# Routing weights in two halves of the pairs, and the first expert layers of pair 0 in one row, in a fused embedding, attention and mixture-of-experts kernel

### What does this kernel compute?

```python
def _L0_ffn_ref(x, Wr, W1s, b1s, W2s, b2s, W1p, b1p, W2p, b2p):
    B, S, D, F, E, K = (8, 512, 64, 256, 8, 2)
    gelu = lambda t: jax.nn.gelu(t, approximate=False)
    shared = gelu(x @ W1s + b1s) @ W2s + b2s
    rw = jax.nn.softmax(x @ Wr, axis=-1)
    topw, topi = jax.lax.top_k(rw, K)
    topw = topw / jnp.sum(topw, axis=-1, keepdims=True)
    mask = jnp.sum(jax.nn.one_hot(topi, E, dtype=topw.dtype) * topw[..., None], axis=-2)
    h = gelu(jnp.einsum('bsd,edf->bsef', x, W1p) + b1p)
    priv = jnp.einsum('bsef,efd->bsed', h, W2p) + b2p
    routed = jnp.einsum('bsed,bse->bsd', priv, mask)
    return shared + routed
...
h = h + _L0_attn_ref(_layernorm(h, axis=-1), ...)
h = h + _L0_ffn_ref(_layernorm(h, axis=-1), ...)
```

### What does the change do?

`route` is now called for one half `c` of the pairs (48 rows of a partition, 384 elements) in four parts. The softmax's sum, reciprocal and product before the selection are gone: the largest is found on the shifted logits (where it is zero), and only the two picked exponentials are normalised. Parts 0 and 1 of half 0 come behind VectorE's slot 32 of the attention, part 2 behind slot 33, the rest behind the drain, mixed with those of half 1. Each half has its own exponential on ACT, its own three transposes (into bank 7), two copies and store; the second half is transposed after the second layers of pair 0, and stored ahead of the load for pair 2. The expert buffers start behind `LAST_DOTS` in the arena, over the buffers of keys and squares, so the row copies of POOL and the first layers no longer wait for the whole attention. In pair 0 TensorE runs all nine first layers (with the first half's transposes behind the third), then the second layers of experts 0 to 6.

```diff
+HALF = PAIRS // 2
...
         two = carver(TREE_END)
+        vb = [two([TILES, P]) for _ in range(2)]
+        sum3 = two([2, RUN, N])
+        LAST_DOTS = two.used[0]
         kbd = [two([2 * SLOTS, H, 8]) for _ in range(2)]
         linb = [two([SLOTS, H, 8]) for _ in range(2)]
         vbt = two([SLOTS, H, 8])
-        vb = [two([TILES, P]) for _ in range(2)]
         sq = [[two([2, W]) for _ in range(2)] for _ in range(2)]
-        sum3 = two([2, RUN, N])
...
-        three = carver()
+        three = carver(LAST_DOTS)
+        rt = [[three([3 * HALF, EXPERTS]) for _ in range(4)] + [three([3 * HALF])] for _ in range(2)]
         gate_t = three([2, 2, N])
...
+        def route(dve, ch, c, *parts):
+            shape = [P, 3 * HALF, EXPERTS]
+            x, e, w, first, most = rt[c]
+            m = most.unsqueeze(2).to_broadcast(shape)
+            m3 = most.rearrange("p (g t) -> p g t", g=3).unsqueeze(3).to_broadcast([P, 3, HALF, EXPERTS])
+            x3, e3 = (y.rearrange("p (g t) e -> p g t e", g=3) for y in (x, e))
+            down = countdown[:, :].unsqueeze(1).to_broadcast(shape)
+            logit = router_all.rearrange("p (g t) e -> p g t e", g=3)[:, :, HALF * c:HALF * c + HALF, :]
+            v = nc.vector
+            if 0 in parts:
+                dve.wait_ge(ev("router_out"), HALF * c + HALF)
+                ch.step(v.tensor_reduce(most.rearrange("p (g t) -> p g t", g=3), logit, AX.X, ALU.max))
+                v.tensor_tensor(x3, logit, m3, ALU.subtract).then_inc(once(f"rt_shifted{c}")[0], 1)
+                dve.wait_ge(*once(f"rt_shifted{c}"))
+            if 1 in parts:
+                dve.wait_ge(*once(f"rt_exp{c}"))
+                ch.step(v.scalar_tensor_tensor(w, x, 0.0, down, ALU.is_equal, ALU.mult))
+                ch.step(v.tensor_reduce(most, w, AX.X, ALU.max))
+                ch.step(v.tensor_tensor(first, w, m, ALU.is_equal))
+                ch.step(v.scalar_tensor_tensor(x, first, MASKED, x, ALU.mult, ALU.add))
+            if 2 in parts:
+                ch.step(v.tensor_reduce(most, x, AX.X, ALU.max))
+                ch.step(v.tensor_tensor(w, x, m, ALU.is_equal))
+                ch.step(v.tensor_tensor(w, w, down, ALU.mult))
+                ch.step(v.tensor_reduce(most, w, AX.X, ALU.max))
+                ch.step(v.tensor_tensor(w, w, m, ALU.is_equal))
+                ch.step(v.tensor_tensor(w, w, first, ALU.add))
+            if 3 in parts:
+                ch.step(v.tensor_tensor(e, e, w, ALU.mult))
+                ch.step(v.tensor_reduce(most, e, AX.X, ALU.add))
+                ch.step(v.reciprocal(most, most))
+                v.tensor_tensor(logit, e3, m3, ALU.mult).then_inc(once(f"gated{c}")[0], 1)
+
+        def keep_gates(dve, c):
+            dve.wait_ge(*once(f"gates_turned{c}"))
+            nc.vector.tensor_copy(gate_t[:, c, :, 0:TXT], bank[7][:, 0:2 * P].rearrange("p (b n) -> p b n", b=2))
+            nc.vector.tensor_copy(gate_t[:, c, :, TXT:N], bank[7][:, 2 * P:2 * P + 2 * TOK].rearrange("p (b n) -> p b n", b=2)
+                                  ).then_inc(once(f"gates_copied{c}")[0], 1)
...
         def combine(dve, s, u):
...
+            if isinstance(s, int) and s == 0:
+                keep_gates(dve, 1)
...
+            def store_gates(c):
+                sp.wait_ge(*once(f"gates_copied{c}"))
+                sp.dma_start(gates_dram.rearrange("(c t) e b n -> c (t e) (b n)", c=2)[c],
+                             gate_t[:, c].rearrange("p b n -> p (b n)")).then_inc(ev("gates_stored"), 16)
+                sp.wait_ge(ev("gates_stored"), 16 * c + 16)
+            store_gates(0)
             sp.wait_ge(*once("zeros_ready"))
             def move(s, u):
+                if isinstance(s, int) and s == 1:
+                    store_gates(1)
...
-            pool.wait_ge(ev("hn2_ready"), PAIRS)
-            pool.wait_ge(ev("router_out"), PAIRS)
+            pool.wait_ge(ev("vt_done"), NVT * PAIRS)
+            pool.wait_ge(ev("lg_done"), RUNS * PAIRS)
...
+                    if isinstance(t1, int) and t1 < 2:
+                        pool.wait_ge(ev("hn2_ready"), PAIRS if t1 else 1)
...
+                if isinstance(s, int) and s == PAIRS:
+                    shares(0)
+            def shares(c):
+                act.wait_ge(*once(f"rt_shifted{c}"))
+                nc.scalar.activation(rt[c][1], rt[c][0], ACT.Exp).then_inc(once(f"rt_exp{c}")[0], 1)
             slots(act, -1, 5, PAIRS - 1, PAIRS + 3, 2, attention)
-            act.wait_ge(*once("rt_shifted"))
-            nc.scalar.activation(rt_x, rt_x, ACT.Exp).then_inc(once("rt_exp")[0], 1)
+            shares(1)
...
-            slots(dve, -1, 5, PAIRS - 1, PAIRS + 3, 2, lambda s, u: attention_dve(dve, s, u))
-            route(dve, ch)
+            def attention(s, u):
+                attention_dve(dve, s, u)
+                if isinstance(s, int) and s == PAIRS:
+                    dve.wait_ge(ev("vt_done"), NVT * PAIRS)
+                    dve.wait_ge(ev("lg_done"), RUNS * PAIRS)
+                    route(dve, ch, 0, 0, 1)
+                if isinstance(s, int) and s == PAIRS + 1:
+                    route(dve, ch, 0, 2)
+            slots(dve, -1, 5, PAIRS - 1, PAIRS + 3, 2, attention)
+            route(dve, ch, 1, 0)
+            route(dve, ch, 0, 3)
+            route(dve, ch, 1, 1)
+            keep_gates(dve, 0)
+            route(dve, ch, 1, 2, 3)
+            nc.vector.memset(yk, 0.0).then_inc(once("yk_zero")[0], 1)
+            dve.wait_ge(*once("yk_zero"))
...
-            pe.wait_ge(ev("hn2_ready"), PAIRS)
-            pe.wait_ge(ev("router_out"), PAIRS)
-            pe.wait_ge(*once("gated"))
...
-            pe.wait_ge(*once("gates_copied"))
+            pe.wait_ge(ev("sq_done"), STEPS * PAIRS)
+            pe.wait_ge(ev("scores_out"), RUNS * PAIRS)
+            pe.wait_ge(ev("h_added"), PAIRS)
+            def turn_gates(c):
+                pe.wait_ge(*once(f"gated{c}"))
                 for b in range(2):
+                    pe.transpose(bank[7][:, b * P:b * P + P],
+                                 router[:, b, HALF * c:HALF * c + HALF, :].rearrange("p t e -> p (t e)"), ident[:, :])
+                pe.transpose(bank[7][:, 2 * P:2 * P + 2 * TOK],
+                             router_tok[:, HALF * c:HALF * c + HALF, :].rearrange("p b e -> p (b e)"),
+                             ident[0:2 * TOK, 0:2 * TOK]).then_inc(once(f"gates_turned{c}")[0], 1)
...
             def experts(s, u):
+                if isinstance(s, int) and s == 0:
+                    up(0, 1, 2)
+                    turn_gates(0)
+                    up(3, 4, 5, 6, 7, 8)
+                    down(s, u, 0, 1, 2, 3, 4, 5, 6)
+                    pe.wait_ge(*once("gates_copied0"))
+                    turn_gates(1)
+                    return
                 up(0, 1)
                 down(s - 1, 1 - u, 7, 8)
+                if isinstance(s, int) and s == 1:
+                    pe.wait_ge(*once("gates_copied1"))
                 up(2, 3)
```

More of the change, by code:

```diff
@@ L552, in attention_dve @@
                                       bank[7][0:2 * TOK, 2 * EXPERTS:3 * EXPERTS].unsqueeze(1)).then_inc(ev("router_out"), 1)
[L554 to L588, removed]
@@ L1659, in _ @@
             slots(pe, -1, 5, PAIRS - 1, PAIRS + 3, 2, attention)
-            pe.wait_ge(ev("hn2_ready"), PAIRS)
-            pe.wait_ge(ev("router_out"), PAIRS)
-            pe.wait_ge(*once("gated"))
-            for c in range(2):
-                for b in range(2):
[L1666 to L1672, removed]
-            pe.wait_ge(*once("gates_copied"))
+            pe.wait_ge(ev("sq_done"), STEPS * PAIRS)
[3 more added lines that the diff above has]
+                pe.wait_ge(*once(f"gated{c}"))
+                for b in range(2):
+                    pe.transpose(bank[7][:, b * P:b * P + P],
[3 more added lines that the diff above has]
+                             ident[0:2 * TOK, 0:2 * TOK]).then_inc(once(f"gates_turned{c}")[0], 1)
             def experts(s, u):
@@ L1731 @@
 ONCE = (
-    ("dve_once", ("ids_ready", "comp_centred", "comp_var", "comp_ready", "comp_copied", "tables_split", "tok_split", "tok_ready", "ln_centred", "ln_var", "hn_ready", "conv_ready", "weights_ready", "tok_in", "top_tok", "top_ready", "mx_done", "rt_shifted", "gated", "gates_copied", "yk_zero")),
-    ("pe_once", ("comp_turned", "tables", "tok_mm", "w_turned", "conv_mm", "tok_turned", "ytok_mm", "qr_mm", "bases_mm", "gates_turned")),
-    ("act_once", ("comp_sq", "comp_std", "tok_gelu", "bn_std", "ln_sq", "ln_std", "rt_exp")),
+    ("dve_once", ("ids_ready", "comp_centred", "comp_var", "comp_ready", "comp_copied", "tables_split", "tok_split", "tok_ready", "ln_centred", "ln_var", "hn_ready", "conv_ready", "weights_ready", "tok_in", "top_tok", "top_ready", "mx_done", "rt_shifted0", "rt_shifted1", "gated0", "gates_copied0", "gated1", "yk_zero", "gates_copied1")),
```

(2 more changed lines are left out.)

### Where does the old version spend its time?

One profiled execution on the slowest core, in us unless ns is written; L12 is line 12 of the kernel. 1 busy time (PEld: TensorE's weight loads), 2 busy tenths in 40 slices (PEclk: granted clock), 3 DMA queues, 4 the chain that ended last, 5 costly groups with the idle time before them and its releaser, 6 DMA issues.

```text
span 1344.4 us, 39193 instructions
## 1 busy us (share of the span) xinstructions
PE 1148.6 (85%) x14463; PEld 887.1 (66%) x14463; DVE 932.7 (69%) x2190; ACT 698.9 (52%) x1537; POOL 635.4 (47%) x711
## 2 busy tenths in 40 slices
PE   2667478249999999999999999997269999999998
PEld 2666254236777777777777777775258888888887
DVE  4665558756877877877877877878646666666665
ACT  0223102116666666666666666664136666666665
POOL 1344775127788788788778778774200000000000
PEclk9876769559999999999999999999579999999999
DMA  9720121000000000000000000000033333333331
GB/s 143 187 81 22 47 54 30 7 3 6 4 6 6 2 4 4 2 4 4 2 4 4 3 3 4 2 0 1 0 109 106 105 104 104 104 104 107 111 109 59
DMA packets 54049, 59.20 MB, mean 44 GB/s; under 512 B 38848, under 2 KB 46784, under 8 KB 49904
## 3 DMA queue, kind: packets, MB, share of 16 engines
q1 hardware_dynamic: 49616, 46.41, 12.8%
q10 hardware_dynamic: 2336, 7.93, 1.8%
q0 software_dynamic: 2048, 4.20, 1.2%
HBM read 52.78 MB, written 3.56 MB: 42 GB/s over the span
## 4 chain that ended last, share of the span: by engine, by line
PE 70%; DVE 17%; ACT 4%; issue 3%; DMA 2%; POOL 1%; DVEq 0%; SPq 0%; ACTq 0%; POOLq 0%
PE bank L1687 12%; PE bank L1705 11%; PE bank L1529 9%; PE bank L1555 9%; PE bank L1587 5%; PE bank L1543 4%; DVE arena L465 4%; PE bank L1570 2%; ACT arena L1033 2%; DMA arena<-id_table 1%; PE bank L1420 1%; PE bank L1366 1%; PE bank L1616 1%; PE bank L1612 1%; PE bank L1702 1%
## 5 line engine op out<-in xcount | busy, mean ns | idle before, releaser
L1111 ACT ACTIVATE arena<-bank,b_col 128x266 f32<-128x266 f32 x576 | 232.9, 483 | 144.4 <-PE bank L1687 144.3
L597 DVE TENSOR_TENSOR arena<-arena 128x532 f32<-128x532 f32 x256 | 179.1, 709 | 121.4 <-ACT arena L1111 109.4
L1033 ACT ACTIVATE arena<-bank 128x798 f32<-128x798 f32 x192 | 160.6, 837 | 95.7 <-PE bank L1529 94.5
L1529 PE MATMUL bank<-arena 64*128 64x133 f32 x2304 | 180.7, 289 | 10.8 <-ACT arena L1033 10.3
L905 POOL COPY arena<-hn_t 128x133 f32 (+1 forms) x32 | 9.6, 302 | 353.5 <-PE bank L1687 349.3
L1687 PE MATMUL bank<-arena,w_both 64*128 64x133 f32 x2304 | 175.8, 290 | 0.9 <-DVE arena L587 0.9
L1529 PEld LDWEIGHTS bank<-arena 64*128 64x128 f32 x2304 | 146.6, 188 | 33.1 <-ACT arena L1033 15.3
L1705 PE MATMUL bank<-arena,w_s 128*64 128x133 f32 x2304 | 165.3, 283 | 0.0
L1687 PEld LDWEIGHTS bank<-arena,w_both 64*128 64x128 f32 x2304 | 144.7, 189 | 24.5 <-ACT arena L1111 11.5
L465 DVE TENSOR_SCALAR arena<-bank,score_c 128x798 f32<-128x798 f32 (+2 forms) x128 | 103.9, 831 | 76.6 <-PE bank L1555 76.6
L1555 PE MATMUL bank<-arena,mix 64*64 64x399 f32 x1536 | 150.8, 507 | 0.0
(11 more groups left out here) (330 smaller groups left out, 2065.1 us busy)
## 6 DMA issues: line engine op xcount, KB each, us to landing
arena<-gate_table SPq DMA_DIRECT2D x32, 1064.0 KB
arena<-id_table ACTq DMA_DIRECT2D x16, 480.0 KB, 5.4
arena<-hn_t SPq DMA_DIRECT2D x32, 66.5 KB, 1.8
out_dram<-arena SPq DMA_DIRECT2D x64, 32.0 KB
arena<-in_x_dram SPq DMA_DIRECT2D x1, 1344.0 KB, 18.9
arena<-in_x_dram SPq DMA_DIRECT2D x1, 1328.0 KB, 21.8
w_both<-in_L_ffn_W1p_dram SPq DMA_DIRECT2D x2, 512.0 KB
root_table<-arena SPq DMA_DIRECT2D x8, 128.0 KB, 1.9
```

Of the source, the lines that this page charges most:

```text
L597: nc.vector.tensor_tensor(h, h, gates[par][:, e].unsqueeze(1).to_broadcast([P, 2, 2, N]), ALU.mult).then_inc(ev("weighted"), 1)
L1033: nc.scalar.activation(sq[i % 2][(u + i // 2) % 2], psum[:, 0:2, 0:W], ACT.Square).then_inc(ev("sq_done"), 1)
L1111: nc.scalar.activation(hg[e][:, c].rearrange("p (b n) -> p b n", b=2), psum[:, 2 * (e % 3):2 * (e % 3) + 2, c * N:c * N + N], ACT.Gelu, bi ...
L1529: ins = mm(bank[half.start // D][:, x * N:x * N + N], kbd[u][half].rearrange("p s h k -> p (s h k)")[:, lo:lo + P], q[u][half, b, :], star ...
```

### How long did it take before?

| | |
|---|---|
| time, median of 3 | 1347.33 us (1346.68 to 1347.71) |
| profiled execution, own time | 1346.16 us |
| its span | 1344.4 us |
| busy PE / DVE / ACT / POOL | 1148.6 / 932.7 / 698.9 / 635.4 us |
| mean granted TensorE clock | 0.926 |

### What happened to the run time?

Run time went down by 1.6%.

The changed kernel took 1325.88 us (median of 4, 1324.71 to 1326.57) against 1347.46 us: a ratio of 0.9843, 95% interval 0.9828 to 0.9858. The median lies 3.4 us under the forecast and 0.4 us under the range's low end.

A forecast was written before the change was run, and what follows sets the result against it. The prediction took DVE's routing to bound the seam between attention and expert stage, and PE the remaining pairs. Gates 16.4 us earlier plus 1.6 us net in pair 0 made 18.0 us: 1329.3 us, likely 1326.3 to 1333.5.

The forecast's parts named there:

- Step 1: Seam between attention and expert stage: DVE sets the time, with 21 routing operations of 0.75 to 0.96 us after the last router copy.
- Step 2: DVE's routing in the seam: an operation on half the pairs, 384 elements, takes about 0.58 us.
- Step 3: Attention drain: twelve operations nearly fill DVE's idle stretches of 3.1 and 3.75 us; last attention copy ends about 1 us later.
- Step 4: Seam, up to the gates' arrival: first weighting starts near 973.0 us instead of 989.43, 16.4 us earlier.
- Step 5: Pair 0 of the expert stage: 3.0 us of first layers leave, weightings at DVE's 0.73 us, second turn adds 0.9; 1.6 net.
- Step 6: Expert stage after pair 0: the remaining pairs are bound by PE and stay as they are.
- the way to a slower kernel: Drain operations and second half's store, delaying pair 2's gates, hold up PE in several pairs: over 20 us, 1351 us; slower 0.02.

### Why was the prediction right in its main steps and 3.4 us short in size?

**The main cause.** Ahead of the change VectorE ran all of the routing, 21 operations of up to 0.96 us on 768 elements each, between the last router copy and the store of the gates, and TensorE stood idle for 21.69 us until the transposes of the result. The change takes most of that off the path. The seam, from the router copy of the last full attention slot to the gate rows of pair 1, fell from 69.00 to 49.49 us, 19.51 us. What each part is worth was measured by taking it away from the changed kernel (1325.88 us), or by adding it alone to the kernel before (1346.89 us beside it):

| part | seam, us | time of that kernel, us |
|---|---|---|
| twelve operations of the first half inside the drain (taken away: seam longer by) | 6.22 | 1331.55 |
| ten operations of the second half under the store and load (taken away: longer by) | 6.22 | 1333.69 |
| 16 in place of 21 operations (alone, in the kernel before: shorter by) | 4.08 | 1341.94 |
| all first layers of pair 0 in a row (taken away: longer by) | 3.45 | 1330.65 |
| first layers 0 to 2 ahead of the first transposes (taken away: longer by) | 0.12 | 1327.74 |

The first four add up to 19.97 us, 0.5 us more than the whole. Parts measured by removal and by addition need not add up; here they nearly do, each being good to some tenths of a microsecond. Some 16.5 us of them are VectorE's routing. The turn, the copies and the store of half the rows are also shorter (the store 1.77 us against 2.50) and were not tried by themselves.

**Step 1, VectorE's routing sets the time between the last router copy and the store of the gates: right.** With only five of the 21 operations dropped the first weighting came 4.75 us earlier behind the last router copy, and the kernel took 1341.94 us against 1346.89 us (ratio 0.9962, 0.9949 to 0.9974).

**Step 2, a half-sized operation takes 0.58 us: right.** The trace has 0.56 us for 384 elements and 0.96 us for 768. So 0.16 us of each does not shrink with the size (twice 0.56 less 0.96), and halving adds that once for each operation: 32 operations instead of 16. It pays since only ten of the 32 stand between the last router copy and the copy of the gates. The Trainium skill's page "VectorE: DVE Perf Modes", section "The TRN2 errata", gives (N + 151)/0.96 ns for an fp32 tensor_tensor addition of N elements; an estimate by it is 557 and 957 ns for 384 and 768, and the trace agrees with its 0.56 and 0.96 us.

**Step 3, twelve operations fit into the drain and lengthen it by about 1 us: right, 1.38 us.** The drain, from the router copy of the last full slot to the last router copy, took 22.73 us and now 24.11. The router copy of slot 32 and the reciprocal behind it stood 3.23 us apart and now 4.22 (0.99 us), the reciprocal and the router copy of slot 33 another 0.16, the last step 0.24. With the twelve operations put behind the drain, the drain was back at 22.72 us and the kernel took 1331.55 us.

**Step 4, the gates arrive 16.4 us earlier: right, 16.80 us** (18.18 between last router copy and first weighting, less the 1.38). The store was taken at 2.5 us and took 1.77 for half the rows; against that the drain grew by 1.38 us where about 1 was forecast, and the load was as before.

**Step 5, pair 0 gives another 1.6 us net: mis-sized, 2.71 us, and the pace was not VectorE's.** The forecast had three terms: 3.0 us of first layers leave the path, the second layers of seven experts then go at VectorE's 0.73 us a weighting, and the second half's transposes add 0.9 us. The chain of waits of the kernel before shows what the first layers cost there, in three blocks between the second layers:

```profile
992.69 1.78 PE bank L1687 x16
...
995.53 1.11 PE bank L1687 x16
...
997.69 0.65 PE bank L1687 x8
```

That is 3.54 us, 0.54 more than forecast. The second layers did not go at VectorE's pace. The seven weightings took 4.45 us in a row, 0.64 us each (the 2.58 us for four in the kernel before says the same; 0.73 is a row of two), and ended at 975.13 us. From the first weighting on the chain of waits stays with TensorE, whose 56 second-layer products took 4.64 us, until 976.80, with the lower clock in their first part. In the kernel before they had taken 4.49 us in four blocks, so this term cost 0.15 us, where seven weightings at 0.73 us would have cost 0.6. The second half's transposes held TensorE for 0.54 us, and with the copies and the weighting behind them 0.69 us in all. So 3.54 less 0.15 less 0.69 gives the 2.7 us. The saving comes from the row of first layers: with the old mixed order put back, pair 0 took 13.84 us instead of 10.80, VectorE sat 2.57 us for Gelus again, and the kernel took 1330.65 us.

**Step 6, the remaining pairs don't change: right.** From the gate rows of pair 1 to the end it took 341.46 us before and 341.42 after, and 341.44 to 341.49 in the five other kernels. The second half's store, feared as the way to a slower kernel, delays nothing there.

**What is left.** 18.0 us were forecast and the seam gave 19.51. The medians differ by 21.6. The other 2.1 us lie ahead of the seam: the last full slot came 1.95 us earlier in the profile of the changed kernel. With the 1.1 us of step 5 and the 0.4 of step 4 this accounts for the 3.4 us by which the forecast was off. In seven kernels, five of them with the changed kernel's code ahead of it and two with the old one, that slot lay between 931.99 and 936.70 us, with both kinds of code in the middle of that spread. A kernel whose seam is 0.12 us longer than the changed kernel's took 1323.83 to 1329.55 us. The medians say the same: median less seam lies between 1275.8 and 1278.5 us in the seven kernels, at 1276.4 for the changed one. The traces also show where most of the scatter arises. POOL's first gather from `root_table`, in the embedding stages, starts at 135.68 us in the kernel before and at 133.73 us in the changed one, which is the whole 1.95 us, and at 133.73 to 138.06 us in the seven. So the two extra microseconds are best read as scatter of the first 140 us, and that part of the miss is luck, which no step of the forecast had. The range's low end, 1326.3 us, left no room for it, and the median fell 0.4 us below.

**The early start was hardly a part of the gain.** Expert buffers over keys and squares let TensorE begin three first layers at 955.90 us, ahead of the first transposes. With all nine behind the transposes the seam was 49.61 us against 49.49, since the Gelus still ended 1.7 us ahead of the gates. What the moved buffers bring beyond this (the first layers may overlap the routing at all) was not taken apart.

### What carries over to other kernels?

Where one engine runs a serial chain between two stages, look for that engine's idle stretches in the drain ahead and for a transfer behind, and cut the chain so that a part goes into each. The price is the fixed cost of each further operation, here 0.16 us for each of 16. Give the next stage's work that needs no result of the chain (here the first layers) to the engines that wait. Price the stage that follows by the engine that will set its pace: here that was TensorE at the lower clock and not VectorE's weightings. Before a small step is put down to a change, compare marks inside the traces: here the stages ahead scattered by up to 4.7 us while the drain repeated within 0.03 us and the stage behind the seam within a tenth.

### What did the runs show of the hardware that was not expected?

Two of the small POOL operations in the drain took longer when VectorE's routing ran beside them. The timeline of the changed kernel:

```profile
943.86 0.56 DVE L567 SCALAR_TENSOR_TENSOR arena<-arena,countdown 128x384 f32<-128x384 f32 x1 [0.66 <-ACT arena L1115]
943.89 0.59 POOL L889 TENSOR_TENSOR arena<-arena,minus_one 128x3 f32<-128x3 f32 x1
...
950.87 0.85 POOL L891 TENSOR_TENSOR arena<-arena,minus_half 128x3 f32<-128x3 f32 x1
950.98 0.56 DVE L573 TENSOR_TENSOR arena<-arena 128x384 f32<-128x384 f32 x1
951.58 0.56 DVE L574 TENSOR_TENSOR arena<-arena,countdown 128x384 f32<-128x384 f32 x1
951.80 0.39 POOL L893 TENSOR_TENSOR arena<-arena 128x3 f32<-128x3 f32 x1
```

With no routing in the drain the same two took 0.20 us each, and in all four kernels with routing there 0.59 and 0.39. Both end about 0.05 us behind the VectorE operation (944.48 against 944.42, 952.19 against 952.14). The second lies on the chain of waits and makes 0.2 of the 1.38 us by which the drain grew. The Trainium skill's page "SBUF — State Buffer", section "SBUF: two separate sides", says that a VectorE operation with two SBUF inputs and a GpSimd operation that reads SBUF lock each other out of a shared port pair, the one that starts first keeping it for the whole instruction. The two slow POOL lines agree with it. The two lines from 950.87 and 950.98 us don't: the POOL operation was running when VectorE's began, and neither took longer (0.85 us as in the kernel before, and 0.56). Spans on POOL are rough, so the sizes are estimates.

TensorE started pair 0's second layers at the lower clock although it had run first layers until 965.6 us. Its granted clock averaged 0.82 from 965 to 970 us, where it worked 0.59 us; it was 0.50 (1.2 GHz) from 970 to 975 us, in which TensorE began after 5.86 us of idleness, and 1.00 (2.4 GHz) from 975 to 980. The windows view of the changed kernel (busy times of PE, PEld, DVE, ACT, POOL with instructions, then the clock):

```profile
965.00:970.00 5.00, 0.59 (x12) 0.40 (x8) 3.00 (x7) 1.88 (x6) 0.37 (x1) 0.82 0.77 245
970.00:975.00 5.00, 3.55 (x32) 3.55 (x34) 4.32 (x7) 0.00 (x0) 0.00 (x0) 0.50 0.46 194
975.00:980.00 5.00, 4.90 (x71) 4.14 (x67) 1.97 (x5) 1.60 (x4) 0.00 (x0) 1.00 0.09 31
```

The same 56 products in a row took 4.64 us here, and 4.50, 4.93 and 5.08 us in the three other kernels with the same order of layers behind the gates. In the one with 4.50 the clock averaged 0.66 over the 5 us in which they began, with TensorE idle for 3.97 us ahead of them.
